# Layer-norm statistics moved from VectorE's batch-norm instructions to the residual's addition and ScalarE

### Which function is being tuned?

```python
def _layernorm(x, axis=-1, eps=1e-05):
    m = jnp.mean(x, axis=axis, keepdims=True)
    v = jnp.var(x, axis=axis, keepdims=True)
    return (x - m) / jnp.sqrt(v + eps)
...
x = _layernorm(x + _L0_attn_ref(x, ...))      # causal self-attention, 16 heads of 16, then a projection
x = _layernorm(x + _L0_xattn_ref(x, ctx, ctx, ...))   # attention in a window of 64, then a projection
x = _layernorm(x + _L0_ffn_ref(x, ...))       # 8 experts of width 64, the best 2 by a gate
```

### Which lines change?

VectorE's addition becomes a `scalar_tensor_tensor` that also writes the sum of each row. ScalarE scales that sum by -1/256 to the negative mean, then squares `z` plus it with a row sum into `sqsum`. GpSimd's addition of epsilon becomes a multiplication by 1/256 and an addition; its power stays. VectorE's layer norm adds the negative mean in place of subtracting the mean. `bn_stats` and `bn_aggr` are gone from VectorE's plan; ScalarE's plan has `squares` at the turns that `statistics` had. All other turns are kept.

```diff
...
+    ("squares", 0): (235, 290, 375, 452, 563, 646, 790, 936, 1103, 1152, 1370, 1455, 1648, 1728, 1804, 1891),
+    ("squares", 1): (514, 669, 808, 926, 1024, 1193, 1327, 1463, 1554, 1694, 1831, 1909, 1967, 2047, 2097, 2138),
+    ("squares", 2): (702, 876, 1004, 1221, 1281, 1369, 1561, 1686, 1763, 1884, 2014, 2095, 2112, 2164, 2187, 2195),
-    ("statistics", 0): (235, 290, 375, 452, 563, 646, 790, 936, 1103, 1152, 1370, 1455, 1648, 1728, 1804, 1891),
-    ("mean_variance", 0): (238, 291, 379, 456, 579, 655, 791, 952, 1109, 1159, 1372, 1462, 1653, 1743, 1829, 1899),
-    ("statistics", 1): (514, 669, 808, 926, 1024, 1193, 1327, 1463, 1554, 1694, 1831, 1909, 1967, 2047, 2097, 2138),
-    ("mean_variance", 1): (529, 673, 816, 968, 1037, 1199, 1329, 1468, 1559, 1695, 1839, 1913, 1973, 2049, 2103, 2140),
-    ("statistics", 2): (702, 876, 1004, 1221, 1281, 1369, 1561, 1686, 1763, 1884, 2014, 2095, 2112, 2164, 2187, 2195),
...
@@ -335,8 +331,10 @@
         attT = [sb(f"attT{i}", [P, KT, P]) for i in (1, 2)]
 
         z = [sb(f"z{i}", [P, D]) for i in (1, 2, 3)]
-        stats = [sb(f"stats{i}", [P, 6]) for i in (1, 2, 3)]
-        meanvar = [sb(f"meanvar{i}", [P, 2]) for i in (1, 2, 3)]
+        rowsum = [sb(f"rowsum{i}", [P, 1]) for i in (1, 2, 3)]
+        squares = sb("squares", [P, D])
+        negmean = [sb(f"negmean{i}", [P, 1]) for i in (1, 2, 3)]
+        sqsum = [sb(f"sqsum{i}", [P, 1]) for i in (1, 2, 3)]
         vareps = [sb(f"vareps{i}", [P, 1]) for i in (1, 2, 3)]
         rstd = [sb(f"rstd{i}", [P, 1]) for i in (1, 2, 3)]
         x1 = sb("x1", [P, 4, D])
@@ -426,8 +424,8 @@
         attT_out = [sem(f"attT_out{i}") for i in (1, 2)]
         proj_psum = [sem(f"proj_psum{i}") for i in (1, 2)]
         summed = [sem(f"summed{i}") for i in (1, 2, 3)]
-        stats_out = [sem(f"stats_out{i}") for i in (1, 2, 3)]
-        mv_out = [sem(f"mv_out{i}") for i in (1, 2, 3)]
+        mean_out = [sem(f"mean_out{i}") for i in (1, 2, 3)]
+        sq_out = [sem(f"sq_out{i}") for i in (1, 2, 3)]
         vareps_out = [sem(f"vareps_out{i}") for i in (1, 2, 3)]
         rstd_out = [sem(f"rstd_out{i}") for i in (1, 2, 3)]
         ln_out = [sem(f"ln_out{i}") for i in (1, 2, 3)]
@@ -946,6 +944,15 @@
                         act.wait_ge(wuv_ready, 1)
                     wait(act, hidT_psum, k - 1)
                     act.activation(uv[:, k % 2], bank_l[0][:], ACT.Tanh, scale=0.5).then_inc(tanh_out, 1)
+                elif step == "squares":
+                    i = which[0]
+                    act.wait_ge(summed[i], k + 1)
+                    wait(act, ln_out[i], k)
+                    act.activation(negmean[i][:], rowsum[i][:], ACT.Copy, scale=-1.0 / D).then_inc(mean_out[i], 1)
+                    act.wait_ge(mean_out[i], k + 1)
+                    wait(act, vareps_out[i], k)
+                    act.activation(squares[:], z[i][:], ACT.Square, bias=negmean[i][:, 0:1],
+                                   accum_out=sqsum[i][:]).then_inc(sq_out[i], 1)
                 elif step == "hidden_out":
                     act.wait_ge(hidT_psum, k + 1)
                     if k == 0:
@@ -1018,15 +1025,8 @@
                     psum, skip = bank_l[0][:, 0:D], x2[:, k % 4]
                 wait(dve, ln_out[i], k)
                 dst = z[i][:] if i != 1 else z[i][:].rearrange("p (a t d) -> p t d a", t=2, d=HD)
-                dve.tensor_tensor(dst, psum, skip, ALU.add).then_inc(summed[i], 1)
-
-            def statistics(i, k):
-                dve.wait_ge(summed[i], k + 1)
-                dve.bn_stats(stats[i][:], z[i][:]).then_inc(stats_out[i], 1)
-
-            def mean_variance(i, k):
-                dve.wait_ge(stats_out[i], k + 1)
-                dve.bn_aggr(meanvar[i][:], stats[i][:]).then_inc(mv_out[i], 1)
+                dve.scalar_tensor_tensor(out=dst, in0=psum, scalar=1.0, in1=skip, op0=ALU.mult, op1=ALU.add,
+                                         accum_out=rowsum[i][:]).then_inc(summed[i], 1)
 
             def layer_norm(i, k):
                 if i == 0:
@@ -1041,7 +1041,7 @@
                     dst, src = y_sb[:, k % 2], z[2][:]
                     wait(dve, out_written[k % 2], 16 * (k // 2))
                 dve.wait_ge(rstd_out[i], k + 1)
-                dve.tensor_scalar(dst, src, meanvar[i][:, 0:1], rstd[i][:, 0:1], ALU.subtract, ALU.mult)\
+                dve.tensor_scalar(dst, src, negmean[i][:, 0:1], rstd[i][:, 0:1], ALU.add, ALU.mult)\
                     .then_inc(ln_out[i], 1)
 
             def gate_step_of(n, k):
@@ -1136,10 +1136,6 @@
                     normalise(which[0], k)
                 elif step == "residual":
                     residual(which[0], k)
-                elif step == "statistics":
-                    statistics(which[0], k)
-                elif step == "mean_variance":
-                    mean_variance(which[0], k)
                 elif step == "layer_norm":
                     layer_norm(which[0], k)
                 elif step == "qk_rest":
@@ -1233,8 +1229,8 @@
                     .then_inc(max_lo[i], 1)
 
             def inverse_std(i, k):
-                pool.wait_ge(mv_out[i], k + 1)
-                pool.tensor_scalar(vareps[i][:], meanvar[i][:, 1:2], EPS, None, ALU.add).then_inc(vareps_out[i], 1)
+                pool.wait_ge(sq_out[i], k + 1)
+                pool.tensor_scalar(vareps[i][:], sqsum[i][:], 1.0 / D, EPS, ALU.mult, ALU.add).then_inc(vareps_out[i], 1)
                 pool.wait_ge(vareps_out[i], k + 1)
                 wait(pool, ln_out[i], k)
                 pool.tensor_tensor(rstd[i][:], vareps[i][:], mhalf[:], ALU.pow).then_inc(rstd_out[i], 1)
```

More of the change, by code:

```diff
@@ L220 @@
     ("residual", 2): (694, 826, 997, 1215, 1246, 1364, 1489, 1679, 1716, 1874, 2004, 2085, 2105, 2161, 2185, 2194),
-    ("statistics", 2): (702, 876, 1004, 1221, 1281, 1369, 1561, 1686, 1763, 1884, 2014, 2095, 2112, 2164, 2187, 2195),
-    ("mean_variance", 2): (718, 887, 1019, 1226, 1291, 1405, 1584, 1693, 1774, 1897, 2041, 2101, 2149, 2171, 2189,
-        2196),
     ("layer_norm", 2): (804, 981, 1082, 1235, 1352, 1476, 1616, 1712, 1869, 1970, 2073, 2102, 2159, 2183, 2192, 2198),
```

### Where does the old version spend its time?

How to read it: one execution, slowest core, us unless ns; L and a number is a source line. 1 busy time by engine, 2 the same in 40 slices (tenths; PEclk the granted TensorE clock), 3 DMA queues, 4 the chain that set the end, 5 groups by cost and what they waited for, 6 DMA issues and landing times.

```text
span 334.4 us, 9723 instructions; the slowest of 8 cores (326.0 to 334.4 us)
## 1 busy us (share of the span) xinstructions
PE 302.5 (90%) x3252; PEld 251.0 (75%) x3252; DVE 263.2 (79%) x623; ACT 188.3 (56%) x457; POOL 247.8 (74%) x496
## 2 busy tenths in 40 slices
PE   8858587979998889999989999999999998999993
PEld 3647465866887778988978887887888887888772
DVE  4797956887897778979879878897897887776774
ACT  2423635736766665874845765766657664556330
POOL 9945859968997877896874869977688796667221
PEclk9997979979999999999999999999999999999999
DMA  6777997555448644153475046728211141400001
GB/s 173 187 179 223 167 255 186 155 161 142 120 107 212 161 114 126 45 151 78 134 224 149 15 110 170 194 71 203 61 25 45 49 131 51 108 6 19 17 16 47
DMA packets 48728, 40.02 MB, mean 120 GB/s; under 512 B 6832, under 2 KB 46120, under 8 KB 48680
## 3 DMA queue, kind: packets, MB, share of 16 engines
q1 hardware_dynamic: 45224, 36.27, 41.7%
q10 hardware_dynamic: 3456, 3.15, 3.7%
HBM read 11.65 MB, written 2.10 MB: 41 GB/s over the span
## 4 chain that ended last, share of the span: by engine, by line
PE 55%; SPq 9%; issue 6%; POOL 4%; DMA 4%; DVE 4%; ACT 1%; POOLq 0%; DVEq 0%; ACTq 0%
PE bank_l L771 10%; PE bank_o L706 7%; PE bank_t L692 6%; PE bank_s L668 6%; PE bank_l L790 5%; SPq L464 4%; PE bank_l L734 3%; PE bank_o L715 3%; SPq L527 3%; PE bank_s L734 2%; PE bank_l L632 2%; PE bank_l L645 2%; PE bank_x L780 2%; DVE negmax L989 2%; DMA stack_q<-negmax_T 2%
## 5 line engine op out<-in xcount | busy, mean ns | idle before, releaser
L989 DVE TENSOR_REDUCE negmax<-bank_s 128x4 f32<-128x512 f32 x128 | 85.3, 682 | 16.6 <-PE bank_s L668 15.6
L906 ACT ACTIVATE probs<-bank_t 128x512 f32<-128x512 f32 x128 | 74.1, 600 | 25.6 <-PE bank_o L706 15.3
L1216 POOL TENSOR_SCALAR_AFFINE_SELECT probs<-probs 128x512 f32<-128x512 f32 x64 | 43.1, 686 | 11.7 <-ACT probs L906 11.0
L706 PE MATMUL bank_o<-probs,val 128*32 128x128 f32 x1024 | 37.6, 281 | 2.1 <-POOL probs L1216 1.2
L1221 POOL TENSOR_SCALAR_AFFINE_SELECT probs<-probs 128x256 f32<-128x256 f32 x64 | 27.1, 423 | 12.7 <-ACT probs L906 11.5
L706 PEld LDWEIGHTS bank_o<-probs,val 128*32 128x32 f32 x1024 | 25.8, 111 | 9.3 <-issue 5.0
L790 PE MATMUL bank_l<-wo_sb,hid 128*128 128x256 f32 x128 | 30.8, 384 | 0.7 <-ACT hid L954 0.7
L1240 POOL TENSOR_TENSOR rstd<-vareps,mhalf 128x1 f32<-128x1 f32 x48 | 28.0, 583 | 4.0
L632 PE MATMUL bank_l<-xT_hl,wqkv_hl 128*128 128x256 f32 x192 | 29.9, 301 | 0.5 <-POOL xT_hl L1266 0.5
L668 PE MATMUL bank_s<-stack_k,stack_q 124*128 124x128 bf16 x256 | 24.3, 225 | 5.4 <-DVE negmax L989 2.6
L668 PE MATMUL bank_s<-stack_ctx,stack_x 124*128 124x128 bf16 x256 | 24.4, 221 | 4.9 <-issue 1.8
(11 more groups left out here) (104 smaller groups left out, 741.1 us busy)
## 6 DMA issues: line engine op xcount, KB each, us to landing
stack_q<-part_q SPq DMA_DIRECT2D x48, 128.0 KB, 2.7
stack_ctx<-part_ctx SPq DMA_DIRECT2D x48, 128.0 KB, 3.1
stack_x<-part_x SPq DMA_DIRECT2D x96, 64.0 KB, 2.0
stack_k<-part_k SPq DMA_DIRECT2D x24, 128.0 KB, 2.5
stack_k<-part_k ACTq DMA_DIRECT2D x24, 128.0 KB, 3.2
xT_sb<-in_xT SPq DMA_DIRECT2D x8, 256.0 KB, 3.8
ctxT_sb<-in_ctxT SPq DMA_DIRECT2D x8, 256.0 KB, 3.3
ctxtok_sb<-in_ctx_tok SPq DMA_DIRECT2D x8, 256.0 KB, 3.5
```

What stands on the lines that cost most here:

```text
L706: mm = pe.matmul(bank_o[VW * a:VW * a + VW, u * P:(u + 1) * P], val[:, k % 4, HPU * u + a, :], probs[:, u, a, :], start=True, stop=True, t ...
L906: act.activation(probs[:, u].rearrange("p a n -> p (a n)"), bank_t[u % 2][:], ACT.Exp, scale=SCALE).then_inc(exped[i], 1)
L989: dve.tensor_reduce(negmax[i][:, HPU * u:HPU * (u + 1)], bank_s[u % 2][:].rearrange("p (a n) -> p a n", a=HPU), AX_X, ALU.max, negate=True ...
L1216: pool.affine_select(out=pr, in_=pr, compare_op=ALU.is_ge, fill=0.0, base=0, pattern=[[0, HPU], [-1, P]], channel_multiplier=1).then_inc(m ...
```

### How long did it take before?

| | |
|---|---|
| time, median of 3 (lowest to highest) | 337.36 us (335.86 to 338.02) |
| the profiled execution | 336.94 us, span 334.4 us on its slowest core (cores 326.0 to 334.4 us) |
| TensorE matmuls busy | 302.5 us, 90% |
| TensorE weight loads busy | 251.0 us, 75% |
| VectorE busy | 263.2 us, 79%, 623 instructions |
| GpSimd busy | 247.8 us, 74%, 496 instructions |
| ScalarE busy | 188.3 us, 56%, 457 instructions |
| DMA | 40.02 MB, mean 120 GB/s |

### What happened to the run time?

New time over old: 1.0177, so slower.

The changed kernel took 342.52 us (median of 4, 340.99 to 343.44), the kernel before 337.69 us beside it (median of 4, 335.86 to 338.83): a ratio of 1.0177, 95% interval 1.0133 to 1.0221. It is slower by 4.8 us, and the time lies inside the forecast range, 4.0 us above the forecast itself.

A forecast was written before the change was run, and what follows sets the result against it. TensorE was taken to set the pace. From 337.4 us, minus 1.5 for VectorE's relief, plus 2.5 for ScalarE's queue and 0.3 for the last layer norm gave 338.7, called 338.5 us; range 333.5 to 344 us.

The forecast's parts named there:

- within 1%: Whole kernel: time within 1% of before, chance 0.43; faster by over 1% had 0.22, slower by over 1% 0.35.
- a credit for VectorE: VectorE's removed statistics, a tenth of its busy time, give back about 1.5 us of its 13 us of the chain.
- a debit for ScalarE's queue: Squares waiting in ScalarE's queue delay the exponential or q/k copy behind by 0.8 us; a few reach TensorE: about 2.5 us.
- the longer chain: Last layer norm: 0.59 us of VectorE replaced by about 0.6 us of ScalarE and two hand-overs, 0.3 us more.
- TensorE sets the pace: Where the change acts, TensorE bounds the kernel, busy 302.5 of 334.4 us; VectorE is second with 79%.
- ScalarE's busy time: ScalarE gains 48 copies and squares, 29.2 us and perhaps 10 more, going from 188 to about 225 us, 67%.
- VectorE's busy time: VectorE loses 28.2 us of statistics, gains 2.4 us for row sums, falling about 26 us to 237 us.

The follow-up runs named there:

- the wait alone: Kernel before, with nothing added to ScalarE but 48 waits for VectorE's sum at the change's turns: 336.37 us, ratio 1.0036.
- both: Kernel before plus ScalarE's copies and squares, each waiting for VectorE's sum and squaring the real z, VectorE's statistics still used: 341.10 us, ratio 1.0127.

### Why was the prediction right in direction and too small?

The forecast was 338.5 us with 333.5 to 344 as its range; 342.5 was measured, slower by 1.8% (1.3 to 2.2%), where within 1% had been called likeliest. That the time still lies in the range is owed to its width: all three terms of the sum, a credit for VectorE, a debit for ScalarE's queue and one for the longer chain, were off to the same side. The main cause of the outcome is the work that ScalarE was given. With ScalarE's copies and squares alone added to the kernel before, reading constants, waiting for no sum and with nobody waiting for them, the slowest core took 1.1% longer and the mean over the cores rose by 3.9 us, a little over half of the 7.2 us of the whole change. TensorE's waits for ScalarE rose with that work alone from 3.0 to 6.0 us, in the mean of the eight cores of one trace, and with the whole change to 7.1 us.

**What held.** TensorE sets the pace and VectorE doesn't. With the whole of ScalarE's step left out and VectorE's statistics gone, the kernel took 334.0 us beside 335.2 before, a ratio of 0.998 (0.991 to 1.005), though VectorE was busy some 19 us less. ScalarE's busy time was put at about 225 us and came to 220.7.

**VectorE's busy time.** A row sum was put at 50 ns more for each addition and VectorE at 237 us. The addition stayed at 517 to 519 ns, but a separate instruction reads the accumulator, 82 or 117 ns; VectorE came to 247.4 us. The 28.2 us removed less 5.1 us of these reads would be 23 us; the fall was 15.8. Part of the rest is in other instructions that grew, such as the subtraction in `ctxT_sb` (799 to 906 ns). It didn't matter, as the time of VectorE was worth so little.

**The credit of 1.5 us for VectorE.** It was worked out from VectorE's share of the recorded chain. With the statistics left out it measured 0.2 us in the mean over the cores, indistinguishable from none, though GpSimd had to wait less long there too. A tenth of an engine's busy time need not be a tenth of its part of the chain: of VectorE's 4% of the chain before, the score maxima alone are 2%.

**The debit of 2.5 us for ScalarE's queue.** This is the step that failed, by size. The mechanism was named: a step in ScalarE's queue delays the exponential or copy behind it. But it was charged as a delay of 0.8 us that reaches TensorE for only "a few of the 48" squares. Measured, in the mean over the cores: 3.9 us for the work, 0.9 us for the wait alone, 5.6 us for both. ScalarE at 56% busy looked like an engine with room; but much of its idle time was time in which it waited for TensorE, and TensorE waited for it next. In the traces ScalarE's share of the chain rose from 1 to 3% to 4 to 6% on every core, with the work alone as with the change. In the last expert layer one square ahead of one copy made TensorE's gap 1.55 us in place of 0.67.

**The chain from sum to normalisation.** It was counted once, at the end of the kernel, with 0.3 us. There it is 0.15 us (2.17 to 2.32 us). But all 48 layer norms have it: GpSimd, which raises the variance to -0.5, waits for the square at the head of an in-order queue, and VectorE then waits for GpSimd at the head of its own. One added wait of GpSimd for ScalarE's square, with nothing else changed, cost 2.0 us more in the mean over the cores (known to about 1.7); VectorE's waits for GpSimd ahead of the first two layer norms rose with it from 7.4 to 10.1 us, and TensorE's for their results from 0.7 to 1.6, in the mean of the eight cores. Moving the squares to later turns halved ScalarE's waits for the sum, raised GpSimd's for the square from 23.9 to 36.4 us and left the kernel at 342.3 us, 2.2% above the 335.2 us of the kernel before on that chip. So nothing was gained by taking the wait from one queue to the next.

**The sum.** -1.5 + 2.5 + 0.3 was 1.3 us. In the mean over the cores it was -0.2 + 5.6 + 2.0 = 7.4, against 7.2 measured. The metric rose by less, 4.8 us: before, the slowest core stood 3.7 us above the mean of its eight in the profiled execution, after 2.3 us. Why the cores lie closer together was not tested.

### What carries over to other kernels?

Where several in-order queues feed each other through short hand-overs, the idle share of the least busy engine is not free for the taking: ask what stands behind the new step in its queue and whether TensorE waits for that, and ask it for every occurrence, not only for the last. The price is far from the whole of the work: here some 31 us more of ScalarE's busy time cost 3.9 us, about an eighth. Moving work off an engine is worth what taking it away is worth, here nothing; measure that by leaving the work out before building the replacement. The mean over the cores tells small effects apart sooner than the slowest core: in seven runs of the kernel before on one chip it lay between 328.6 and 330.7 us, the time itself between 333.1 and 337.6.

### What did the runs show of the hardware that had not been expected?

A row sum of `scalar_tensor_tensor` added nothing to the operation itself (519 ns against the 517 of the plain addition over 128x256), and 82 or 117 ns in a reading of its own. ScalarE's reading took 188 ns, but began about 0.1 us before the square's end, and the next instruction started at that end (the reading at 332.32 us, the square's end and the next start at 332.41 us, on the slowest core after the change), so that in the queue the copy and the square occupied 0.74 us (331.67 to 332.41) and not the 0.90 us that their three means add up to. That is most of why ScalarE's busy time rose by 32.4 us where its three new groups come to 43.4.
